# The image loops of a two-layer image kernel, written out or kept as hardware loops

## The diff under test

One copy of the loop body for the inner images.

In layer 0 the images 1 to 12 (`range(1, IMGS - 3)`), and in layer 1 the seven pairs of images 1 to 14, are no longer written out one after the other, but are the body of one hardware loop on each engine. `img` is then a register expression in the body: waits compare with values computed from it, DMA addresses are computed from it, and the three `sem_inc` named above appear. In layer 0 `all_images` is called by all five engines, with 12 passes; in layer 1 each engine has a loop of its own, with 7 passes of two images.

```diff
--- before.py
+++ after.py
@@ -370,7 +370,7 @@
         def all_images(eng, image):
             for img in (-2, -1, 0):
                 image(img, NCH)
-            for img in range(1, IMGS - 3):
+            with eng.Fori(1, IMGS - 3) as img:
                 image(img, NCH)
             for img in (IMGS - 3, IMGS - 2, IMGS - 1):
                 image(img, NCH)
@@ -1139,7 +1139,7 @@
             sp.wait_ge(s_factors, 1)
             sp.dma_start(corner_d.rearrange("i c e -> c i e"), factors).then_inc(s_cout, 16)
             sp.wait_ge(s_cout, 16)
-            for it in range((IMGS - 2) // 2):
+            with sp.Fori(0, (IMGS - 2) // 2) as it:
                 image(it * 2 + 1, 1, True, True, True)
                 image(it * 2 + 2, 0, True, True, True)
             image(IMGS - 1, 1, True, True, False)
@@ -1198,7 +1198,7 @@
             for blk in range(DR):
                 move_down(0, 0, blk, NST)
             image(0, 0, True, False, True)
-            for it in range((IMGS - 2) // 2):
+            with pool.Fori(0, (IMGS - 2) // 2) as it:
                 image(it * 2 + 1, 1, True, True, True)
                 image(it * 2 + 2, 0, True, True, True)
             image(IMGS - 1, 1, True, True, False)
@@ -1302,7 +1302,7 @@
             for k in range(TOK):
                 pe.wait_ge(s_win[k], 4 * (IMGS // TOK))
             image(0, 0, True, False, True)
-            for it in range((IMGS - 2) // 2):
+            with pe.Fori(0, (IMGS - 2) // 2) as it:
                 image(it * 2 + 1, 1, True, True, True)
                 image(it * 2 + 2, 0, True, True, True)
             image(IMGS - 1, 1, True, True, False)
@@ -1382,7 +1382,7 @@
             for i in range(NST - 4, IMGS):
                 window(i)
             image(0, 0, True, False, True)
-            for it in range((IMGS - 2) // 2):
+            with act.Fori(0, (IMGS - 2) // 2) as it:
                 image(it * 2 + 1, 1, True, True, True)
                 image(it * 2 + 2, 0, True, True, True)
             image(IMGS - 1, 1, True, True, False)
@@ -1528,7 +1528,7 @@
                 low_stage(0, 0, st)
             wrap_stage(0, 0)
             image(0, 0, True, False, True)
-            for it in range((IMGS - 2) // 2):
+            with dve.Fori(0, (IMGS - 2) // 2) as it:
                 image(it * 2 + 1, 1, True, True, True)
                 image(it * 2 + 2, 0, True, True, True)
             image(IMGS - 1, 1, True, True, False)
```

## What the kernel has to compute

```python
# layer 0: linear attention over the 16384 positions of an image
qkv = einsum('bxyc,cf->bxyf', gn(x), w_qkv)           # 4 heads of 32
q = softmax(q over the 32 channels) * scale;  k = softmax(k over positions)
context = einsum('bhdn,bhen->bhde', k, v)
out = einsum('bhde,bhdn->bhen', context, q)
x = x + layernorm(out @ w_out + b_out) * g_ln + b_ln
# layer 1: circular 7x7 depthwise convolutions (FFT in the reference), a gated 8-step recurrence
gate_A = sigmoid(conv(gn(x), gate_A_kernel)); gate_B = sigmoid(conv(gn(x), gate_B_kernel))
a = spatial(A_kernel) * gate_A;  b = conv(gn(x), B_kernel) * gate_B
h = log-space scan of h_t = (1 - z) h_(t-1) + z softplus(b), z = sigmoid(a), 8 equal steps
x = x + h @ W_out + b_out
```

## Where the time went without the edit

| | before |
|---|---|
| median of 3 executions | 6420.6 us (6419.38 to 6436.69) |
| profiled execution, its own time | 6436.69 us |
| profiled span | 6434.9 us, 131484 instructions |
| PE busy | 5598.9 us (87%), 51252 instructions |
| PEld / DVE / ACT / POOL busy | 80% / 67% / 61% / 65% |
| mean DMA rate | 224 GB/s |
| mean granted TensorE clock | 0.956 |

### Its profile

The page is one execution under the profiler, slowest core; times in us unless marked ns, Lnnn a source line. Parts: engine busy times, 40 slices in busy tenths (PEclk is TensorE's granted clock), DMA queues, the critical chain, the costliest instruction groups (busy, mean ns, idle before and its releaser), DMA issues. The chain is left out here.

```text
span 6434.9 us, 131484 instructions
## 1 busy us (share of the span) xinstructions
PE 5598.9 (87%) x51252; PEld 5148.7 (80%) x51252; DVE 4312.7 (67%) x5123; ACT 3940.2 (61%) x5128; POOL 4181.0 (65%) x3608
## 2 busy tenths in 40 slices
PE   6789999999999999999972688888888888888887
PEld 5578888888888888888862578887788888887787
DVE  6367777777767777777745966676666777666653
ACT  5677777777777777777522456565555555655554
POOL 0146676766676666767674967777677677777651
PEclk9899999999999999999985799999999999999999
DMA  5357777777777777777664599999999999999987
GB/s 130 131 158 224 225 224 222 225 223 219 226 227 223 222 223 224 220 223 225 180 177 129 144 248 261 255 264 251 247 257 258 267 268 264 265 259 262 247 239 212
DMA packets 1239104, 1439.13 MB, mean 224 GB/s; under 512 B 142960, under 2 KB 1025396, under 8 KB 1238516
## 3 DMA queue, kind: packets, MB, share of 16 engines
q1 hardware_dynamic: 1238516, 1431.07, 78.4%
HBM read 999.09 MB, written 431.64 MB: 222 GB/s over the span
## 5 line engine op out<-in xcount | busy, mean ns | idle before, releaser
L1231 PE MATMUL psC<-wide,xhl 128*128 128x256 bf16 x6144 | 1057.8, 283 | 55.6 <-DMA wide<-toeplitz_wide 42.9
L1228 PE MATMUL psC<-wide,xhl 128*128 128x192 bf16 x6144 | 877.5, 253 | 0.0
L1161 POOL TENSOR_TENSOR stage<-stage,nrow 128x1024 f32<-128x1024 f32 x240 | 621.9, 2591 | 375.9 <-DMA stage<-x_by_block_row 359.9
L1178 POOL COPY down<-xhl 48x448 f32<-48x448 f32 x512 | 526.1, 1028 | 470.7 <-PE psC L1237 371.7
L787 POOL TENSOR_TENSOR y<-y,grow 128x1024 f32<-128x1024 f32 x256 | 604.9, 2363 | 344.1 <-DVE y L654 344.1
L1322 ACT ACTIVATE xhl<-psC 128x512 f32<-128x512 f32 x512 | 303.2, 598 | 690.8 <-PE psC L1237 689.2
L1237 PE MATMUL psC<-narrow,down 128*128 128x96 bf16 x6144 | 539.4, 213 | 168.2 <-POOL down L1181 103.0
L1228 PEld LDWEIGHTS psC<-wide,xhl 128*128 128x128 bf16 x6144 | 646.8, 116 | 20.2
L1231 PEld LDWEIGHTS psC<-wide,xhl 128*128 128x128 bf16 x6144 | 597.9, 116 | 70.8 <-issue 53.8
L1429 DVE SCALAR_TENSOR_TENSOR xhl<-xhl,psC 128x512 f32<-128x512 f32 x512 | 347.2, 680 | 454.7 <-ACT xhl L1322 454.4
L1337 ACT ACTIVATE hT<-psH 128x512 f32<-128x512 f32 x512 | 304.6, 595 | 536.6 <-PE psH L1273 536.1
(11 more groups left out here) (167 smaller groups left out, 13786.8 us busy)
## 6 DMA issues: line engine op xcount, KB each, us to landing
wide<-toeplitz_wide SPq DMA_DIRECT2D x1024, 140.0 KB, 5.9
xa<-in_x SPq DMA_DIRECT2D x256, 512.0 KB, 4.7
xb<-in_x SPq DMA_DIRECT2D x256, 512.0 KB, 3.9
xc<-in_x SPq DMA_DIRECT2D x256, 512.0 KB, 5.7
x_rows<-xc SPq DMA_DIRECT2D x256, 512.0 KB
res<-x_rows SPq DMA_DIRECT2D x256, 512.0 KB, 9.4
out<-res SPq DMA_DIRECT2D x256, 512.0 KB, 8.4
stage<-x_by_block_row SPq DMA_DIRECT2D x225, 512.0 KB, 9.4
```

The costliest lines, as they stand in the source:

```text
L1161: nc.gpsimd.tensor_tensor(v, v, nrow[:, 0:1, :].to_broadcast([P, NP_, C]), ALU.mult).then_inc(s_scaled, 1)
L1178: nc.gpsimd.tensor_copy(dst[lo, :, :, 0:last], src[lo, :, 0:NQ, CW:])
L1228: nc.tensor.matmul(dst[:, :, :, 2:], lhs, tab[:, :, 32 + part * 12:44 + part * 12], start=False, stop=False)
L1231: nc.tensor.matmul(dst, lhs, tab[:, :, part * 16:part * 16 + 16], start=(n == 0), stop=False)
```

## Forecast, written ahead of the run

Layer 0 was taken as limited by TensorE matmuls (2466.7 of 2550 us busy), layer 1 as TensorE 2230 of 2700 us with DMA at 0.91. Jumps 50 plus register waits 20 and 20: 6420.6 + 90 = about 6510 us, range 6415 to 6650.

## Timing with the edit

Change in run time: +0.54%.

| | before | after |
|---|---|---|
| median | 6419.99 us (6418.14 to 6436.69, 4 runs) | 6459.44 us (6454.68 to 6470.68, 4 runs) |
| ratio of the times, 95% interval | | 1.0054 (1.0034 to 1.0075) |
| profiled span | 6434.9 us | 6476.0 us |
| instructions | 131484 | 143235 |
| mean granted TensorE clock | 0.956 | 0.953 |

The kernel became slower by 0.54%, some 35 to 39 us. First the rows of after that answer to the earlier trace rows: busy time by engine in the same two windows, then the instruction queues (packets, MB, share) and the waits (us in total, times, longest).

The account below looks back on a forecast made before the run.

Parts of the forecast that it names:

- Each pass fetches its code again.: In the rolled loops of both layers, long bodies were expected to fetch their code from memory again on each pass.
- The price of the jumps: 11 jumps back in layer 0 at 3.9 us, 6 in layer 1 at 5.9: 78 us, 50 us exposed.
- The price of the register waits: Waits against register values: 0.1 us per layer 0 chunk, 20 us; 0.05 us per layer 1 block, 20 us.
- SyncE's dynamic addresses as free: Dynamic addresses load SyncE's queue, which waits over 1000 us on xc (layer 0) and psC (layer 1): no cost.
- The other side: Layer 1: resident body ends TensorE's issue idle (87.2 + 53.8 us), about 6290 us; over 0.3% faster, chance 0.13.

## Looking back

### Why the prediction had the direction right and the size wrong

The prediction was 6510 us, 90 us over before: 50 for the jumps back of the loops, 40 for waits that compare with register values. The change cost 39 us by the medians, 0.54% (0.34 to 0.75%).

**The cause.** In layer 0 TensorE sets the pace (its matmul row is busy 97% of the time), and its rolled body, 1479 matmuls, is too long to stay with the engine. Each of the 11 jumps back makes it fetch code: the branch takes 3.3 to 4.06 us, the matmuls already issued cover 1.75 us of it, and 1.6 to 2.3 us of empty array remain, 22.1 us in all. After 6 of the 11 gaps the granted clock was at its lower level for a stretch, which cost another 1.8 us each, 10.8 us in all. Together with 0.8 us elsewhere this is 33.7 of the 35.2 us by which layer 0 grew in the traces. With layer 0 rolled on TensorE alone the whole kernel was slower by 0.46% (0.31 to 0.60%), with it rolled on the other four engines alone by 0.09% (-0.06 to 0.24%), with layer 1 alone rolled by 0.04% (-0.11 to 0.19%). With TensorE rolled by two images a pass, so 5 jumps, it was 0.26%.

**"Each pass fetches its code again."** In layer 0 right for TensorE, with two instruction packets more for each jump on queue q8, and by its pause of 2.5 to 2.8 us for SyncE; wrong for GpSimd, VectorE and ScalarE, which with 131 to 326 instructions a pass went on 0.25 to 0.30 us after their branch. In layer 1, with 466 and 467 instructions, ScalarE and VectorE paused for 2.8 to 3.7 us. That long bodies are the reason was tried in the setup's loop: with 308 or 616 matmuls a pass the taken branch of TensorE takes 0.21 to 0.24 us, with 1232 it takes 5.12 us, with more instruction packets.

The Trainium skill describes this in its page Runtime: NRT & Kernel Launch, section Instruction fetch mechanics: instruction memory is filled in sequence, and a taken branch to code outside what is held forces a fetch by DMA and a stall. The traces agree, with 3.3 to 4.06 us for TensorE's branch in layer 0 and 0.2 us for the short body.

**The price of the jumps, 50 us.** The sum took 3.9 us for a fetch in layer 0 and 5.9 in layer 1, after the times of data transfers, and counted 50 of 78 us as exposed. TensorE's branches took 3.3 to 4.06 us in layer 0, near the first figure, and 3.8 to 4.9 us in layer 1, below the second. Layer 0's part of the 50 is 27 us, and its jumps cost 33.7: the gaps were 22.1, and the half clock, which the sum did not have, came on top. That the two are near each other is in part luck. In layer 1 the exposed part was about 7 us instead of some 23: TensorE already stood still for 1.8 to 3.5 us at the same place of every second image before, and the jump hides partly in that wait. With layer 1 alone rolled the same six places showed 12 us. As layer 1 scatters by over 30 us from execution to execution, 7 to 12 us is what six places in two traces show, not a proven cost.

**The price of the register waits, 40 us.** This is the step that failed. The prediction took a register operation for each of some 15 waits a chunk of layer 0 and let 0.1 us a chunk through, 20 us, and 20 us more in the chain of layer 1. The trace has 74 such operations in an image of 16 chunks, under 5 a chunk, nearly all of 32 ns (2264 in the whole kernel, against 88 before). None shows in layer 0: the last rolled image, with 64 of them and no taken jump, takes 191.3 us, as every image did before, and with two images a pass the images between jumps take 191.3 to 191.4. The operations run while matmuls issued earlier keep the array full. In layer 1 nothing beyond the scatter shows either: with the whole of layer 1 rolled, jumps and all, the kernel took 0.04% more, at most 12 us by the interval.

**SyncE's dynamic addresses as free.** It held in layer 0: with some 3500 more register operations and 2300 more moves in the whole kernel SyncE still waited 884 us for xc, the tile that layer 0 stores, and rolling it with the three other engines cost that layer nothing (2864.3 us against 2864.9). In layer 1 it still waited 802 us for psC, the product that frees the tables (981 before, not the over 1000 that the prediction read), which makes it likely; it was not run by itself.

**The other side, a resident body that ends issue idle.** It did not come: TensorE's bodies did not stay, the issue idle at the two convolution lines of layer 1 went from 141 to 118 us only, and the layer became no faster (2837.0 us against 2830.0). What that idle is stays open.

In one sum: register work in two layers that cost nothing measurable (40 us taken), jumps in layer 1 that hid in a wait (23 taken, 7 to 12 found), gaps in layer 0 a little shorter than taken (27 taken, 22 found), and a clock that fell after them (0 taken, 10.8 found).

### What to carry to other kernels

Price a rolled loop per jump back and per engine, not per instruction: ask which engine sets the pace, whether its body is short enough to stay (here 616 matmuls did and 1232 did not), and whether work issued earlier or a wait that is there anyway covers the fetch. Where a long body must be rolled on the pacing engine, twice the work per pass halves the bill (34 us became 18 here), and engines with slack can be rolled for next to nothing (0.09% for four of them, -0.06 to 0.24%). If the pacing engine is TensorE, add to each gap what the clock may take after it.

### What the runs showed of the hardware that was not expected

- Of eight gaps of 1.9 to 2.3 us in an otherwise full TensorE six were followed by a stretch at 1.2 GHz that cost 1.8 us, and two of the same length (2.30 us at 1928 us, 1.92 us at 2317 us) were not; nor were the three of 1.6 to 1.8 us. So the length of the gap alone does not decide it. The Trainium skill describes TensorE's clock as a gate with two levels, set by recent activity (TensorE: Matmul & The Clock Gate, Part 1: The HAM clock gate); the trace shows the two levels 0.5 and 1.0 and no other.
- TensorE's taken branch: 0.21 to 0.24 us with 308 or 616 matmuls in the body, 3.3 to 4.2 us with 1479 in layer 0, 3.8 to 6.1 us in layer 1 with 3136, 5.1 us with 1232 in the setup. The record of TensorE's branch seems to hold the fetch; on the other engines the branch takes 40 to 74 ns, and what would be the fetch shows as distance to the next instruction (2.5 to 2.8 us on SyncE in layer 0).
- The matmuls that TensorE had already issued covered the same 1.75 us of each of the 11 branches of layer 0.
- Register operations ahead of a wait cost a full TensorE nothing: most take 32 ns, and an image takes 191.3 us with or without them.
